# The x*D term moved into the scan as a diagonal matmul, x turned once for the projections, the last stage's sums split between GpSimd and VectorE

## The diff under test

In the scan, the row order's second direction also loads its x (`load_x`), and one matmul with a diagonal matrix of the summed D adds x*D into PSUM, beside the matmul that fetches the first direction's y. Step 5 of each unit moves from VectorE's multiplies to GpSimd's, eight of 24 instead of seven. In the projections, GpSimd copies each chunk of x once into column order (`turn`, three copies per chunk), and TensorE and GpSimd read that copy for the column order; VectorE's quadratic product (`quad`) stands ahead of the wait for the logarithm. The output stage loads y alone, has no product with x, and adds its two halves on different engines: half 0 on GpSimd, half 1 on VectorE.

```diff
@@ -554,7 +554,7 @@
 KC = 2 * C + 64
 NPR = NS // 2
 POOL_PAIRS = (3, 5, 7)
-POOL_STEPS = (3, 7, 11, 13, 15, 19, 23)
+POOL_STEPS = (3, 5, 7, 11, 13, 15, 19, 23)
 DVE_STEPS = tuple(s for s in range(3 * NPR) if s not in POOL_STEPS)
 CLAMP = 20.0
 
...
@@ -621,12 +622,11 @@
         fence = sem("fence")
         block = ctx.enter_context(nc.Block())
 
-        def order(tile, o, c, h, n):
-
-            t0 = CT * c + HT * h
+        def order(rows, par, k, o, c, h, n):
+
             if o == 0:
-                return tile[:, t0:t0 + n]
-            return tile.rearrange("p (r w) -> p w r", r=IMG)[:, t0 // IMG:(t0 + n) // IMG, :]
+                return xm[rows, par, k, CT * c + HT * h:CT * c + HT * h + n]
+            return xt[rows, c % 2, k, HT * h:HT * h + n]
 
         def halves(eng, body):
 
@@ -744,23 +744,25 @@
                 for k in range(PER_IMG):
                     c, j = k // PER, k % PER
                     free(b, k)
+                    if j == TILES // 2:
+                        pe.wait_ge(turned, 3 * (PAIRS * b + c) + 3)
                     if j < TILES:
                         o, m0 = j // 3, 128 * (j % 3)
                         for h in range(2):
-                            pe.matmul(bank(k, h), wk[:, o, 0, m0:m0 + 128], order(xm[:, par, 0, :], o, c, h, HT),
+                            pe.matmul(bank(k, h), wk[:, o, 0, m0:m0 + 128], order(slice(0, 128), par, 0, o, c, h, HT),
                                       start=True, stop=False)
-                        pe.matmul(bank(k, 0), wk[0:64, o, 1, m0:m0 + 128], order(xm[0:64, par, 1, :], o, c, 0, HT),
+                        pe.matmul(bank(k, 0), wk[0:64, o, 1, m0:m0 + 128], order(slice(0, 64), par, 1, o, c, 0, HT),
                                   start=False, stop=True)
-                        pe.matmul(bank(k, 1), wk[64:128, o, 2, m0:m0 + 128], order(xm[64:128, par, 2, :], o, c, 1, HT),
+                        pe.matmul(bank(k, 1), wk[64:128, o, 2, m0:m0 + 128], order(slice(64, 128), par, 2, o, c, 1, HT),
                                   start=False, stop=True).then_inc(raw_full, 1)
                     else:
                         for h in range(2):
                             for o in range(2):
                                 pe.matmul(bank(k, h)[64 * o:64 * o + 64, :], wk[:, o, 0, 2 * C:KC],
-                                          order(xm[:, par, 0, :], o, c, h, HT), start=True, stop=False)
+                                          order(slice(0, 128), par, 0, o, c, h, HT), start=True, stop=False)
                             for o in range(2):
                                 mm = pe.matmul(bank(k, h)[64 * o:64 * o + 64, :], wk[0:64, o, 1, 2 * C:KC],
-                                               order(xm[0:64, par, 1, :], o, c, h, HT), start=False, stop=True)
+                                               order(slice(0, 64), par, 1, o, c, h, HT), start=False, stop=True)
                         mm.then_inc(raw_full, 1)
 
             halves(pe, body)
@@ -853,12 +855,12 @@
                     for j in range(TILES):
                         n, o = TILES * g + j, j // 3
                         l = l_ps(j)
+                        at = step(b, n_of(c, j) + 1, last)
+                        if at:
+                            quad(*at)
                         dve.wait_ge(l_done, n + 1)
                         dve.wait_ge(m_done, n + 1)
                         nc.vector.scalar_tensor_tensor(l, m_t[:, j % 2], -0.5, l, ALU.mult, ALU.max).then_inc(p_done, 1)
-                        at = step(b, n_of(c, j) + 1, last)
-                        if at:
-                            quad(*at)
                         dve.wait_ge(p_done, n + 1)
                         nc.vector.tensor_tensor(l, l, e_t[:, j % 3], ALU.min).then_inc(q_done, 1)
                         dve.wait_ge(q_done, n + 1)
@@ -878,10 +880,20 @@
                 pool.wait_ge(dt_done, TILES * g + j + 1)
                 after(pool, u_out[j], 16 * g)
                 dt = dt_o[:, o, k].rearrange("p h t -> p (h t)")
-                u = u_o[:, o, k, :]
-                if o:
-                    dt, u = (a.rearrange("p (w r) -> p w r", r=IMG) for a in (dt, u))
-                nc.gpsimd.tensor_tensor(u, dt, order(xm[:, par, k, :], o, c, 0, CT), ALU.mult).then_inc(u_done, 1)
+                nc.gpsimd.tensor_tensor(u_o[:, o, k, :], dt, order(slice(0, 128), par, k, o, c, 0, CT),
+                                        ALU.mult).then_inc(u_done, 1)
+
+            def turn(b, par, c, k):
+
+                g = PAIRS * b + c
+                if k == 0:
+                    if c == 0:
+                        hold(pool, x_in[par], images_in(b, par), fence)
+                    if not (isinstance(g, int) and g < 2):
+                        hold(pool, u_done, TILES * (g - 1), fence)
+                        hold(pool, raw_full, PER * (g - 1), fence)
+                cols = xm[:, par, k, :].rearrange("p (r w) -> p w r", r=IMG)[:, CT * c // IMG:CT * (c + 1) // IMG, :]
+                nc.gpsimd.tensor_copy(xt[:, c % 2, k, :].rearrange("p (w r) -> p w r", r=IMG), cols).then_inc(turned, 1)
 
             def split(b, c, part):
 
@@ -913,6 +925,11 @@
                             times_x(b, par, c - 1, TILES - 1)
                         elif not (isinstance(b, int) and b == 0):
                             times_x(b - 1, 1 - par, PAIRS - 1, TILES - 1)
+                        if j in (0, 1, 3):
+                            if c + 1 < PAIRS:
+                                turn(b, par, c + 1, (0, 1, 3).index(j))
+                            elif not last:
+                                turn(b + 1, 1 - par, 0, (0, 1, 3).index(j))
                         if j in (1, 2, 3, 4):
                             if c:
                                 split(b, c - 1, j - 1)
@@ -923,11 +940,14 @@
                     for part in range(4):
                         split(b, PAIRS - 1, part)
 
+            for k in range(3):
+                turn(0, 0, 0, k)
             halves(pool, body)
...
-    sel_h, red_h, alog_h, ident = io
+def build_scan(nc, io, xn, dts, us, bcs, bps, ysc, n_img):
+    sel_h, red_h, alog_h, ident, ds_h = io
+    xrow = xn.rearrange("a p t -> (a p) t")
     yrow = ysc.rearrange("s a p t -> s (a p) t")
     WI = 4 * NCHK
...
@@ -1004,6 +1030,17 @@
                     sp.dma_start(c_u[64 * h:64 * h + 64, d],
                                  rows(32 * d + NS)[:, h].to_broadcast([64, NPR, CT])).then_inc(u_in[d], 16)
 
+            def load_x(b, w, v):
+                cc = unit_of(w)[1]
+                if not (isinstance(v, int) and v == NCHK):
+                    hold(sp, red_done, STEPS * (v - 1) + 2 * NPR + 1, fence)
+                top = SHIFT * IMG
+                for h in range(2):
+                    lo = CT * cc + HT * h
+                    for t0, t1, at in (((0, top, L), (top, HT, top)) if lo == 0 else ((0, HT, lo),)):
+                        sp.dma_start(x_t[64 * h:64 * h + 64, :, t0:t1],
+                                     xrow[:, bass.ds(b * L + at, t1 - t0)].rearrange("(q p) t -> p q t", p=64)).then_inc(x_in, 16)
+
             def store(b, w, v):
                 o, cc, d = unit_of(w)
                 if opens(w):
@@ -1019,6 +1056,8 @@
                     v = WI * b + w
                     if not (first and w == 0):
                         hold(sp, prod_done, STEPS * v, fence)
+                        if unit_of(w)[0] == 0 and not opens(w):
+                            load_x(b, w, v)
                         if w + 1 < WI or not last:
                             load(b + (w + 1) // WI, (w + 1) % WI)
...
         def in_of(b, w):
             return N_IN * (WI // 2 * b + w // 2) + N_IN
 
         @block.tensor
         def _(pe):
-            pe.wait_ge(const_in, 64)
+            pe.wait_ge(const_in, 80)
             pe.wait_ge(a_done, 3)
+            pe.wait_ge(dx_done, 3)
 
             def spread(b, w, s):
 
@@ -1060,6 +1104,10 @@
                     after(pe, y_evac, 3 * v + q - 1)
                     if not opens(w):
                         pe.matmul(Y(3 * w + q), same[:], y_sb[:, unit_of(w)[1], q, :], start=True, stop=False)
+                        if unit_of(w)[0] == 0:
+                            if q == 0:
+                                pe.wait_ge(x_in, x_of(b, w))
+                            pe.matmul(Y(3 * w + q), dx_w[:, q, :], x_t[:, q, :], start=False, stop=False)
                 pe.wait_ge(prod_done, STEPS * v + s + 1)
                 for h in range(2):
...
@@ -1160,6 +1208,11 @@
                 nc.vector.memset(dA(s)[:, 0:1], 0.0)
                 nc.vector.memset(dA(s)[:, CT + 1:CT + 2], 0.0).then_inc(ends_done, 1)
             dve.wait_ge(ends_done, 2)
+            dve.wait_ge(const_in, 80)
+            nc.vector.tensor_reduce(dsum[:], ds_sb[:], AX_X, ALU.add).then_inc(ds_done, 1)
+            dve.wait_ge(ds_done, 1)
+            for q in range(3):
```

(114 more changed lines are left out.)

## The program it belongs to

```python
xs = _cross_scan(xc)                      # row order, column order, and both reversed: b, 4, 192, 3136
x_dbl = jnp.einsum('bkdl,kcd->bkcl', xs, x_proj_weight)
dts, Bs, Cs = jnp.split(x_dbl, [12, 12 + 16], axis=2)
dts = jnp.einsum('bkrl,kdr->bkdl', dts, dt_projs_weight)
dts = jax.nn.softplus(dts + dt_projs_bias[None, :, :, None])
A = -jnp.exp(A_logs).reshape(4, 192, 16)
# per step t: h = exp(dt*A) * h + (dt*x) * B ;  y = sum over 16 states of h * C
ys = _selective_scan(xs, dts, A, Bs, Cs)
ys = ys + Ds.reshape(1, 4, d, 1) * xs
y = _cross_merge(ys, h, w)                # the four directions are added in row order
y = (y - mu) * rsqrt(var + eps) * ln_weight + ln_bias
```

## Baseline

| | before |
|---|---|
| median of 3 | 21,221.99 us (21,221.65 to 21,222.45) |
| profiled execution | 21,220.53 us, span 21,218.7 us |
| PE busy | 16,258.9 us (77%) |
| DVE busy | 18,936.0 us (89%) |
| ACT busy | 10,243.6 us (48%) |
| POOL busy | 15,154.9 us (71%) |
| mean granted PE clock | 0.788 of full speed |
| HBM read / written | 2,000.43 / 507.38 MB |

### Profiler output for the unedited kernel

The page is one execution under the profiler, slowest core; times in us unless marked ns, Lnnn a source line. Parts: engine busy times, 40 slices in busy tenths (PEclk is TensorE's granted clock), DMA queues, the critical chain, the costliest instruction groups (busy, mean ns, idle before and its releaser), DMA issues. The chain is left out here.

```text
span 21218.7 us, 290175 instructions
## 1 busy us (share of the span) xinstructions
PE 16258.9 (77%) x83096; PEld 5510.0 (26%) x83096; DVE 18936.0 (89%) x21113; ACT 10243.6 (48%) x19687; POOL 15154.9 (71%) x5780
## 2 busy tenths in 40 slices
PE   8999999999987777777777777777777777777752
PEld 5555555532221111111111111111111111111112
DVE  5555555579989999999999999999999999999986
ACT  4444444467764444444444444444444444444443
POOL 0000000046669999999999999999999999999988
PEclk9999999988987777777777777777777777777765
DMA  0000000056665666666666666666666666666668
GB/s 22 18 18 18 18 18 17 18 174 230 226 214 122 135 126 134 129 131 131 127 135 129 135 127 131 131 131 133 126 135 127 135 129 130 131 128 135 128 142 230
DMA packets 1091858, 2520.55 MB, mean 119 GB/s; under 512 B 247606, under 2 KB 398648, under 8 KB 1075328
## 3 DMA queue, kind: packets, MB, share of 16 engines
q1 hardware_dynamic: 1090688, 2508.11, 52.6%
HBM read 2000.43 MB, written 507.38 MB: 118 GB/s over the span
## 5 line engine op out<-in xcount | busy, mean ns | idle before, releaser
L1235 POOL TENSOR_TENSOR c_pr<-c_hs,c_c_u 128x1568 f32<-128x1568 f32 x3072 | 9929.8, 3236 | 1040.9 <-DVE c_hs L1199 761.9
L1133 ACT ACTIVATE c_psum<-c_dt_u,c_a_neg 128x784 f32<-128x784 f32 x6144 | 5641.8, 918 | 7476.7 <-DVE c_hs L1199 7419.7
L1199 DVE TENSOR_TENSOR_SCAN c_hs<-c_psum,c_dbx 128x785 f32<-128x785 f32 (+1 forms) x4352 | 7606.2, 1770 | 20.9 <-issue 20.9
L1065 PE MATMUL c_psum<-c_pr,c_red 128*64 128x392 f32 x24576 | 7222.4, 707 | 1.3 <-POOL c_pr L1235 1.3
L1054 PE MATMUL c_psum<-c_br_u,c_sel 48*128 48x512 bf16 (+1 forms) x8704 | 2966.6, 433 | 4024.7 <-DVE c_dbx L1176 3925.3
L1176 DVE TENSOR_TENSOR c_dbx<-c_u_u,c_psum 128x784 f32<-128x784 f32 x4352 | 4086.9, 939 | 39.6 <-PE c_psum L1054 39.6
L1224 POOL TENSOR_TENSOR c_dbp<-c_u_u,c_bp_u 128x784 f32<-128x784 f32 x1792 | 3312.4, 1848 | 105.9 <-DVE c_hs L1199 63.7
L1199 DVE TENSOR_TENSOR_SCAN c_hs<-c_psum,c_dbp 128x785 f32<-128x785 f32 (+1 forms) x1792 | 3186.0, 1778 | 0.0
L196 POOL TENSOR_TENSOR a_xpb<-a_x_sb,a_pb_sb 98x768 f32<-98x768 f32 x128 | 231.1, 1806 | 4062.5 <-DVE a_x L285 4048.9
L1065 PEld LDWEIGHTS c_psum<-c_pr,c_red 128*64 128x64 f32 x24576 | 1790.2, 177 | 3403.3 <-issue 3120.7
L1054 PEld LDWEIGHTS c_psum<-c_br_u,c_sel 48*128 48x128 bf16 x8704 | 522.4, 101 | 8208.9 <-DVE c_dbx L1176 7004.6
(11 more groups left out here) (119 smaller groups left out, 17276.6 us busy)
## 6 DMA issues: line engine op xcount, KB each, us to landing
c_c_u<-scr_bc SPq DMA_DIRECT2D x512, 1568.0 KB, 28.7
c_dt_u<-scr_dt SPq DMA_DIRECT2D x512, 588.0 KB, 7.3
c_u_u<-scr_u SPq DMA_DIRECT2D x512, 588.0 KB, 10.9
c_bp_u<-scr_bc SPq DMA_DIRECT2D x512, 588.0 KB, 22.1
scr_dt<-p_dt_o SPq DMA_DIRECT2D x384, 392.0 KB, 3.1
scr_u<-p_u_o SPq DMA_DIRECT2D x384, 392.0 KB, 2.4
scr_y<-c_y_sb SPq DMA_DIRECT2D x256, 294.0 KB, 17.7
d_yin<-scr_y SPq DMA_DIRECT2D x32, 2352.0 KB, 14.5
```

The source lines that it names most:

```text
L1065: mm = pe.matmul(Y(3 * w + q)[64 * h:64 * h + 64, :], red[:], pr[:, s % RP, HT * h:HT * h + HT], start=(p == 0 and opens(w)), stop=(p == N ...
L1133: nc.scalar.activation(dA(s)[:, data], dt_u[:, d, s // NPR, :], ACT.Exp, scale=a_neg[:, k, s:s + 1]).then_inc(exp_done, 1)
L1199: nc.vector.tensor_tensor_scan(hs[:, s % RH, way], dA(s)[:, way], added, 0.0, ALU.mult, ALU.add).then_inc(scan_done, 1)
L1235: nc.gpsimd.tensor_tensor(pr[:, s % RP:s % RP + 2, :], hs[:, s % RH:s % RH + 2, data], c_u[:, d, s % NPR:s % NPR + 2, :], ALU.mult).then_i ...
```

## Expected

VectorE was taken to bound the scan and pace the projections. Scan -200, output -125 and projections +20 sum to -305, so about 20,915 us, with a range of 20,790 to 21,020.

## Measured

Faster: a run takes 2.6% less time than it did.

| | before | after |
|---|---|---|
| median | 21,222.22 us (21,221.65 to 21,223.92) | 20,671.62 us (20,671.09 to 20,676.53) |
| ratio | | 0.9741, 95% interval 0.9724 to 0.9758 |
| layer 0, to the first quadratic product | 4,388.4 us | 4,394.1 us |
| projections, from there to the first scan | 1,949.8 us | 1,769.4 us |
| scan, to the last scan's start | 14,192.9 us | 13,973.8 us |

The change is faster by 551 us. By stages of the two profiled executions it is +6 - 180 - 219 - 150 = -544 us (spans 21,218.7 and 20,674.7). The forecast had +20, -200 and -125: the scan and the output came out close to it, the projections did not.

A forecast was written before the change was run, and what follows sets the result against it.

The forecast's parts named there:

- Scan, forecast -200: Scan stage: one multiply per unit moves off VectorE, 0.86 us in each of 256 units, 220 us; 20 may return.
- GpSimd at 97%: Scan: GpSimd, with a new wait before step 7, becomes the bound, some +500 us; chance of slower 0.04.
- The 20 us held back for late spreads of B: Scan stage: late spreads of B may give back 20 us of the 220 us gained.
- Output, forecast -125: Output stage: without x an image moves 7.2 of 9.6 MB at the same rate; 8 us from each of 16 images.
- Projections, forecast +20: Projections: quadratic product starts together with GpSimd's every time, dependent operations follow directly, so the removed wait is lost again; +20 us.
- TensorE did not pace the stage: Projections: turned x shortens TensorE's matmuls, but VectorE, busy 1,794 of 1,900 us, paces them.
- The two dependent operations: Projections: with the quadratic product moved ahead, two dependent VectorE operations follow each other directly; part of the +20 us.

The follow-up runs named there:

- the third test: Kernel before, plus a wait: GpSimd's product dt*x waits for VectorE's quadratic product of the tile two further on; 21,127.25 us, ratio 0.9956.

## Afterwards

### Why the prediction was wrong: the order of two products on VectorE and GpSimd

The kernel went from 21,222 to 20,672 us; 20,915 us had been forecast, with a range from 20,790 to 21,020. The direction was right. Of the 243 us between forecast and result, some 200 are in the projections, 25 in the output stage and 19 in the scan. The main cause of the gain is one multiply per scan unit taken from VectorE: with that move alone the kernel took 21,001 us, and the scan stage lost 220 of its 14,193 us. The second cause, and the one that the prediction missed, is in the projections, 180 us, where VectorE's quadratic product no longer waits for GpSimd's product dt*x and TensorE reads the turned x. The third is the output stage, 150 us. (The quadratic product is (e - 2) * e, with e the exponential that ScalarE wrote; it reads e twice from SBUF, the core's on-chip memory.)

**Scan, forecast -200, measured -219: right.** The step was that VectorE bounds the scan and that each of 256 units loses one multiply of it, 0.86 us from one start to the next, 220 us in all. GpSimd at 97% did not become the bound, and the new wait before its product for step 7 did no harm. The 20 us held back for late spreads of B were not needed: with step 5 moved, the scan stage is 13,974 us long with the x*D matmuls and 13,973 us without them. Matmuls and loads that fall into an engine's idle time were free here.

**Output, forecast -125, measured -150: close in size, incomplete in mechanism.** The step was that without x an image moves fewer bytes at an unchanged rate and goes from 41 to 33 us; from one image's sum to the next it went from 39.8 to 31.0 us, at 229 GB/s before and 230 after. But the bytes are not the whole of it. With x left out and both sums on GpSimd the stage took 595 us and moved 206 GB/s; giving one sum to VectorE took off the last 58 of the 150 us. The forecast named the split only as something beside the bytes, so that its size came close is in part luck.

**Projections, forecast +20, measured -180: this step failed.** The prediction read that the quadratic product takes 2.36 us beside GpSimd's product and 1.24 where that one ended early, and took this for two operations that slow each other while both run. From that it said: moved ahead of the logarithm's wait, the product starts together with GpSimd's every time, so it stays slow. Two readings of traces and one run stand against it:

1. In the kernel before, VectorE's and GpSimd's rows at one tile in column order (start us, us, engine, line, operation):

```profile
5010.86 0.97 DVE L858 SCALAR_TENSOR_TENSOR p_psum<-p_m_t,p_psum 128x784 f32<-128x784 f32 x1
5011.02 2.25 POOL L884 TENSOR_TENSOR p_u_o<-p_dt_o,p_xm 128x784 f32<-128x784 f32 x1 [0.53 <-DVE p_dt_o L867]
...
5011.74 2.37 DVE L848 SCALAR_TENSOR_TENSOR p_m_t<-p_e_t 128x784 f32<-128x784 f32 x1
```

GpSimd's product runs from 5,011.02 to 5,013.27. The quadratic product is shown from 5,011.74 and ends at 5,014.11, 0.84 us after GpSimd's end. That is nearly its whole duration alone (0.97): it did not run at half speed, it waited. So it is in all: from 4,500 to 5,100 us of that trace, 119 of 121 quadratic products began while GpSimd's product dt*x was running, and every one of the 119 ended 0.82 to 0.84 us after that product; the other two took 0.97 us. GpSimd's product was not slowed in return: its mean is 2.05 us here and 2.06 us in the third test, where the quadratic product goes ahead of it. The 1.24 us in which the prediction saw a mild case is the same rule: GpSimd's operation ended soon after the start.

2. In the kernel after, with the quadratic product first:

```profile
5009.98 0.97 DVE L869 TENSOR_TENSOR p_dt_o<-p_xb,p_psum 128x784 f32<-128x784 f32 x1
5010.87 0.97 DVE L850 SCALAR_TENSOR_TENSOR p_m_t<-p_e_t 128x784 f32<-128x784 f32 x1
5011.03 2.52 POOL L883 TENSOR_TENSOR p_u_o<-p_dt_o,p_xt 128x784 f32<-128x784 f32 x1 [1.28 <-DVE p_dt_o L869]
...
5011.75 0.97 DVE L863 SCALAR_TENSOR_TENSOR p_psum<-p_m_t,p_psum 128x784 f32<-128x784 f32 x1
...
5012.76 0.98 DVE L865 TENSOR_TENSOR p_psum<-p_psum,p_e_t 128x784 f32<-128x784 f32 x1
```

The quadratic product is VectorE's next instruction behind its write of dt (L869), and GpSimd's product is released by that write. VectorE starts at 5,010.87, GpSimd 0.16 us later. VectorE keeps its 0.97 us, and the wait lands on GpSimd: 2.52 us in place of the 1.85 that the contiguous product takes undisturbed. "Together" was not together: 0.16 us decide who pays, and GpSimd had idle time to pay with. With the quadratic product moved ahead and nothing else changed, its mean fell from 2.04 to 1.10 us, and that of GpSimd's product rose from 2.05 to 2.59.

3. The kernel before was given one wait more, which makes GpSimd's product start after VectorE's quadratic one. VectorE's program stayed as it was. The mean quadratic product fell from 2.04 to 1.16 us and the projections from 1,950 to 1,855 us. With the quadratic product moved instead they took 1,851 us. So the gain comes from who starts first, not from hiding the wait for the logarithm.

The Trainium skill states the rule on its page "SBUF — State Buffer", section "SBUF: two separate sides": a VectorE operation with two SBUF inputs and a GpSimd operation that reads SBUF take a shared pair of ports under an exclusive lock, and the one that starts first has it for the whole instruction. This case's trace agrees: 0.82 to 0.84 us after GpSimd's end, and 0.97 us where VectorE was first. VectorE's other three operations per tile read PSUM beside SBUF, and neither side waits for the other: in the rows of the kernel after, L863 and L865 begin while GpSimd's product is on its way and take 0.97 and 0.98 us, and next to L858 of the kernel before GpSimd's product keeps its 2.25 us.

**Why the parts add up to more than their sum.** With only the quadratic product moved ahead the projections lost 99 us, with only x turned 43, and with both 180. Before the change two engines were near their limit at once: VectorE 94% busy, and TensorE 93%. TensorE's four strided matmuls of a column-order tile take 3.13 us against 1.58 in row order. With VectorE relieved alone, TensorE became 98% busy and stopped the gain; with TensorE relieved alone (77% busy), VectorE rose to 97%. The prediction said that TensorE did not pace the stage. That was nearly true before the change, where VectorE waited 33 of 1,600 us for the logarithm, a wait that was gone with the turned x alone, and that alone gave 43 us, and no longer true once VectorE was faster; the turned x is what let the faster VectorE count. What remains after the change is other work of GpSimd, which is 92% busy in this stage: of 134 quadratic products between 4,500 and 5,100 us none began during GpSimd's product dt*x, where 119 of 121 had before, but 67 began during a copy that turns x (mean 1.37 us) and 44 during a subtraction of the splitting (about 2.0 us). So their median is 1.33 us and not 0.97.

**What held of that step.** The two dependent operations do follow each other with less overlap: the pitch from L863 to L865 is 5,012.76 - 5,011.75 = 1.01 us where independent operations have 0.88 (L850 to L863). It is 0.13 us per tile, by estimate 50 us in 384 tiles, and it is inside the 180.

### What to carry to other kernels

When an operation's duration varies between two values, set its end beside the end of what runs on the other engine before calling it a slowdown: a constant distance there is a wait, and then swapping who starts first moves the cost to the engine that has idle time (here 0.94 us came off VectorE's product and 0.54 went onto GpSimd's). If two engines are both over 90% busy in a stage, price the pair of reliefs together, as each alone only shows the other's limit. A byte count gives a stage's time only as long as the order of its operations keeps the transfers going at the old rate.

### What the runs showed of the hardware

- A strided SBUF read of x (56 elements apart) doubles a matmul's time on TensorE, as two rows of the kernel before show, the first in column order, the second in row order, both at a granted clock of 1.00 of full speed (2.4 GHz):

```profile
5006.80 3.13 PE L750 MATMUL p_psum<-p_xm,p_wk 128*128 128x392 f32 x4 [0.69 <-ACT p_xb L780]
...
5028.65 1.58 PE L750 MATMUL p_psum<-p_xm,p_wk 128*128 128x392 f32 x4
```

  Reading it on GpSimd in a product costs 2.25 us against 1.85.
- GpSimd's one-input copies hold up VectorE's two-input product as well, not only its two-input products: where GpSimd's product was made to wait for the quadratic one, 66 of 131 quadratic products began during a copy, with a mean of 1.73 us in place of 0.97.
- The second to start pays on either side. In the kernel before, GpSimd's subtractions of the splitting took 2.41 us on average and its casts 1.59; with the quadratic product ahead of GpSimd's product dt*x they took 1.68 and 0.83 to 0.91.
- VectorE's strided sum of 96x3136 elements in the output stage takes from 5.95 to 10.89 us (median 10.21), as its row for the kernel after shows:

```profile
L1431 DVE TENSOR_TENSOR d_yf<-d_yin x16: 5953/10210/10892, 20175.3 to 20632.7; 96x3136 f32<-96x3136 f32 x16
```

  The first of the 16 meets no GpSimd operation and takes 5.95 us. The other 15 all begin during GpSimd's own sum and end 7.57 to 7.60 us after it, again a constant distance, as here (8.36 us from 20,410.33 is 20,418.69, and the end is at 20,426.27). Why the distance is longer than 5.95 us no run shows.

```profile
20410.33 8.36 POOL L1400 TENSOR_TENSOR d_yf<-d_yin 96x3136 f32<-96x3136 f32 x1
```

```profile
20416.21 10.06 DVE L1431 TENSOR_TENSOR d_yf<-d_yin 96x3136 f32<-96x3136 f32 x1
```

- In the projections TensorE's mean granted clock was 0.99 of full speed (2.4 GHz) with the quadratic product moved alone, where TensorE was 98% busy, and 0.82 with x turned alone, at 77%, so part of that time was spent at the lower level, 1.2 GHz. The lower clock did not make the stage longer there: it took 1,907 us, against 1,950 in the kernel before at a clock of 0.90.
